# A three-layer interaction network in fp32: chunk 0's tiles picked on TensorE in fp32r parts, and field tiles that signal in twos

## The diff under test

Chunk 0's picking matmul becomes two fp32r matmuls that add up in PSUM: the 0/1 matrix (copied to fp32r by VectorE) with the high part of `own` and with its low part. VectorE makes all three ahead of its first product. Separately, the fields' second part is loaded by two transfers of 512 KB in place of one of 1 MB, and every two tiles have a semaphore of their own, so that a product waits for its two tiles alone.

```diff
-PART_LOADS = (4, 1)
+SPLIT_LOADS = (1, 1, 2, 1, 1)
+        own_hi = z1_hi[0:P0, 0, 0:CHUNK]
+        own_lo = z1_lo[0:P0, 0, 0:CHUNK]
...
         def fields_ready(eng, q, h):
-            eng.wait_ge(fields_here[h][q % PART_RINGS[h]], 16 * PART_LOADS[h] * (q // PART_RINGS[h] + 1))
+            ring = PART_RINGS[0]
+            eng.wait_ge(fields_here[h][q % ring], 16 * SPLIT_LOADS[h] * (q // ring + 1))
...
                 if h == 1:
-                    src = bass.AP(xf.tensor, first + 2 * h * GROUP_ROWS * ROW,
-                                  [[ROW, 2 * GROUP_ROWS], [0, Q // COPIES], [1, ROW]])
-                    sp.dma_start(slot[:, 0:ROW], src).then_inc(here, 16)
+                    for i in range(2):
+                        src = bass.AP(xf.tensor, first + 2 * h * GROUP_ROWS * ROW + i * (ROW // 2),
+                                      [[ROW, 2 * GROUP_ROWS], [0, Q // COPIES], [1, ROW // 2]])
+                        sp.dma_start(slot[:, i * (ROW // 2):(i + 1) * (ROW // 2)], src).then_inc(here[3 + i], 16)
                     return
...
-                    fields_ready(dve, q, int(t >= PARTS[1][0]))
+                    fields_ready(dve, q, t // SPLIT)
...
+            dve.wait_ge(pick_made, 3)
+            nc.vector.tensor_copy(pick_r[:, :], pick[:, :]).then_inc(pick_r_made, 1)
+            dve.wait_ge(own_here, 16 * len(ROWS0))
+            nc.vector.tensor_copy(own_hi, own[:, :]).then_inc(own_hi_made, 1)
+            dve.wait_ge(own_hi_made, 1)
+            nc.vector.tensor_tensor(own_lo, own[:, :], own_hi.bitcast(fp32), ALU.subtract).then_inc(own_lo_made, 1)
...
-                    pe.wait_ge(own_here, 16 * len(ROWS0))
-                    pe.wait_ge(pick_made, 3)
+                    pe.wait_ge(pick_r_made, 1)
+                    pe.wait_ge(own_hi_made, 1)
...
-                nc.tensor.matmul(expanded[t % len(expanded)][0:P0, :], pick[:, at:at + P0], own[:, :],
-                                 start=True, stop=True).then_inc(expanded_made, 1)
+                rows = expanded[t % len(expanded)][0:P0, :]
+                nc.tensor.matmul(rows, pick_r[:, at:at + P0], own_hi, start=True, stop=False)
+                if t == 0:
+                    pe.wait_ge(own_lo_made, 1)
+                nc.tensor.matmul(rows, pick_r[:, at:at + P0], own_lo, start=False, stop=True).then_inc(expanded_made, 1)
```

More of the change, by code:

```diff
@@ L88, in cin_kernel @@
         wl_sb = sb("wl_sb", [128, 6])
+        pick_r = sb("pick_r", [P0, P0 + SPT * SPT * (EXPANDED - 1)], fp32r)
         pick = sb("pick", [P0, P0 + SPT * SPT * (EXPANDED - 1)])
@@ L136, in cin_kernel @@
         shifted_here = [sem(f"shifted_here{k}") for k in range(PAIRS)]
-        fields_here = [[sem(f"fields{h}_{i}_here") for i in range(PART_RINGS[h])] for h in range(2)]
+        fields_here = [[sem(f"fields{h}_{i}_here") for i in range(PART_RINGS[0])] for h in range(SIDE)]
         z0_made = sem("z0_made")
@@ L152, in cin_kernel @@
         pick_made = sem("pick_made")
+        pick_r_made = sem("pick_r_made")
+        own_hi_made = sem("own_hi_made")
+        own_lo_made = sem("own_lo_made")
         expanded_made = sem("expanded_made")
@@ L243, in load_fields @@
                 ring = PART_RINGS[h]
-                slot, here = field_parts[h][q % ring], fields_here[h][q % ring]
+                slot = field_parts[h][q % ring]
+                here = [at[q % ring] for at in fields_here]
                 if q >= ring:
@@ L255, in load_fields @@
                                   [[ROW, 2 * GROUP_ROWS], [0, Q // COPIES], [1, ROW // 2]])
-                    sp.dma_start(slot[:, i * (ROW // 2):(i + 1) * (ROW // 2)], src).then_inc(here, 16)
+                    sp.dma_start(slot[:, i * (ROW // 2):(i + 1) * (ROW // 2)], src).then_inc(here[i], 16)
                 for i in range(2):
@@ L259, in load_fields @@
                                   [[ROW, GROUP_ROWS], [0, Q // COPIES], [1, ROW // 2]])
-                    sp.dma_start(slot[H * i:H * (i + 1), ROW:ROW + ROW // 2], src).then_inc(here, 16)
+                    sp.dma_start(slot[H * i:H * (i + 1), ROW:ROW + ROW // 2], src).then_inc(here[2], 16)
             load_own(0)
```

## The program it belongs to

```python
# x: 512 x 40 x 16, fp32; w0: 128 x (40*40), w1, w2: 128 x (64*40), wl: 1 x 192
prev, direct = x, []
for w, b in ((w0, b0), (w1, b1), (w2, b2)):
    wr = w.reshape(o, h, m)
    out = relu(einsum('bhd,bmd,ohm->bod', prev, x, wr) + b[None, :, None])
    prev = out[:, :64]
    direct.append(out[:, 64:])
y = concatenate(direct, axis=1).sum(-1) @ wl.T
```

## Where the time went without the edit

| what | value |
|---|---|
| time, median of 3 | 488.46 us |
| profiled execution | 489.11 us |
| its span | 487.3 us |
| granted TensorE clock | 1.00 |
| PE busy | 478.1 us (98%) |
| DVE busy | 443.5 us (91%) |
| POOL busy | 354.9 us (73%) |
| ACT busy | 318.1 us (65%) |
| DMA busy share, 10 to 20 us | 1.06 |
| DMA busy share, 55 to 60 us | 0.97 |
| fp32r matmuls of 512 columns, start to start | 0.23 us |
| PE busy in 110 to 140 us | 30.00 of 30.00 us |

### One profiled run, no edit

The page is one execution under the profiler, slowest core; times in us unless marked ns, Lnnn a source line. Parts: engine busy times, 40 slices in busy tenths (PEclk is TensorE's granted clock), DMA queues, the critical chain, the costliest instruction groups (busy, mean ns, idle before and its releaser), DMA issues.

```text
span 487.3 us, 6761 instructions
## 1 busy us (share of the span) xinstructions
PE 478.1 (98%) x2472; PEld 312.5 (64%) x2472; DVE 443.5 (91%) x333; ACT 318.1 (65%) x406; POOL 354.9 (73%) x155
## 2 busy tenths in 40 slices
PE   8999996999999999999999999999999999999998
PEld 3444564666776766677676667766666776667765
DVE  3687998999999999999999999999999999997777
ACT  1347386685966768596675959667595866759331
POOL 1070597988879698887969878796987879698710
DMA  7999963556535363653546465354555536041000
GB/s 213 260 248 237 235 213 111 162 188 189 189 115 203 103 214 124 189 189 111 190 117 192 147 189 186 102 200 123 160 178 184 181 99 192 1 140 77 0 1 0
DMA packets 23552, 74.95 MB, mean 154 GB/s; under 512 B 4191, under 2 KB 5456, under 8 KB 21472
## 3 DMA queue, kind: packets, MB, share of 16 engines
q1 hardware_dynamic: 22688, 74.13, 51.1%
q10 hardware_dynamic: 832, 0.40, 0.4%
HBM read 74.51 MB, written 0.00 MB: 153 GB/s over the span
## 4 chain that ended last, share of the span: by engine, by line
PE 78%; DMA 8%; DVE 4%; SPq 3%; issue 3%; ACT 2%; POOL 1%; DVEq 0%; ACTq 0%; POOLq 0%
PE acc L727 25%; PE acc L664 15%; PE acc L700 13%; PE acc L705 12%; PE acc L701 12%; DMA fields<-xf 5%; DVE z L334 4%; DMA w_raw<-w 2%; SPq L213 1%; POOL z_lo L481 1%; ACT prev L523 1%; SPq L256 1%; PE acc L691 1%; SPq L260 0%; ACT w_hi L633 0%
## 5 line engine op out<-in xcount | busy, mean ns | idle before, releaser
L481 POOL TENSOR_TENSOR z_lo<-z,z_hi 128x1024 fp32r<-128x1024 f32 x147 | 348.0, 2391 | 84.8 <-ACT z_hi L505 84.5
L334 DVE TENSOR_TENSOR z<-prev,fields 128x1024 f32<-128x1024 f32 (+2 forms) x224 | 365.5, 1672 | 31.4 <-ACT prev L517 16.5
L505 ACT CAST z_hi<-z 128x1024 fp32r<-128x1024 f32 x147 | 154.0, 1049 | 77.2 <-PE acc L705 38.3
L727 PE MATMUL acc<-z,w_sb 128*64 128x256 f32 x1280 | 141.7, 381 | 0.0
L700 PE MATMUL acc<-z_hi,w_hi 128*128 128x512 f32 x294 | 123.9, 421 | 3.1 <-ACT prev L523 3.1
L727 PEld LDWEIGHTS acc<-z,w_sb 128*64 128x64 f32 x1280 | 90.6, 137 | 49.9 <-issue 6.1
L701 PE MATMUL acc<-z_hi,w_lo 128*128 128x512 f32 x294 | 114.8, 390 | 0.0
L664 PE MATMUL acc<-z,w_sb 120*128 120x512 f32 x224 | 99.1, 592 | 0.0
L705 PE MATMUL acc<-z_lo,w_hi 128*128 128x512 f32 x294 | 91.2, 392 | 2.4 <-POOL z_lo L481 2.4
L523 ACT ACTIVATE prev<-acc,bias_sb 32x512 f32<-32x512 f32 x128 | 82.5, 644 | 2.5
L664 PEld LDWEIGHTS acc<-z,w_sb 120*128 120x128 f32 x224 | 42.5, 190 | 47.7 <-issue 46.0
(11 more groups left out here) (36 smaller groups left out, 62.1 us busy)
## 6 DMA issues: line engine op xcount, KB each, us to landing
shifted<-xs SPq DMA_DIRECT2D x45, 384.0 KB
fields<-xf SPq DMA_DIRECT2D x32, 512.0 KB, 5.4
fields<-xf SPq DMA_DIRECT2D x16, 1024.0 KB, 5.2
fields<-xf SPq DMA_DIRECT2D x32, 256.0 KB, 6.3
shifted<-xs SPq DMA_DIRECT2D x45, 96.0 KB
own<-xs SPq DMA_DIRECT2D x16, 192.0 KB
shifted<-xs SPq DMA_DIRECT2D x15, 192.0 KB
own<-xs SPq DMA_DIRECT2D x16, 48.0 KB
```

Source lines behind the costliest of these rows:

```text
L334: return nc.vector.tensor_tensor(z.rearrange("p (t n) -> p t n", n=CHUNK), prev[:, None, :].to_broadcast([128, b - a, CHUNK]), slot[:, at ...
L481: nc.gpsimd.tensor_tensor(z1_lo[:, slot, :], z1[:, slot, :], z1_hi[:, slot, :].bitcast(fp32), ALU.subtract).then_inc(z1_lo_made, 1)
L505: nc.scalar.copy(z1_hi[:, n % RING1, :], z1[:, n % RING1, :]).then_inc(z1_hi_made, 1)
L727: last = nc.tensor.matmul(acc[H * h:H * (h + 1), :], w2_sb[:, j * H:(j + 1) * H], z2[:, at:at + HALF], start=g == 0 and t == a, stop=g == ...
```

## On the chip

New time over old: 1.0089, so slower.

The changed kernel takes 494.12 us (median of 8 runs, 492.16 to 495.18). The kernel before, in the same comparison, takes 489.65 us (median of 8, 488.19 to 491.97). The ratio is 1.0089, 95% interval 1.0065 to 1.0112: slower by 0.9%. The profiled execution took 493.54 us, its span is 491.7 us, 4.4 us more than before.

A forecast was written before the change was run, and what follows sets the result against it. TensorE, without rest from about 110 us, was taken as the bound, so only the start could move the end: 488.46 - 0.3 (field signals) + 0.1 (extra issue), picks 0, gives 488.2 us, between 486.9 and 489.1.

The forecast's parts named there:

- the first: Full stretch from about 110 us: TensorE never rests, nothing there changes, so the end moves only by the start's gain or loss.
- the way of getting slower: Whole kernel: slower by over 0.2%, chance 0.08.
- The picks as two fp32r matmuls: Chunk 0's start: about 3.1 us less TensorE work, layer 0 ends 2 to 3 us earlier, 0 us kept behind w1.
- The finer field signals: Before 110 us: VectorE's 1.69 us wait goes; only TensorE's last gap, 0.33 us, lies behind VectorE, so 0.3 us counted.
- The extra issue ahead of w1's last transfers: Start: one more issue of about 0.6 us and smaller rows, behind a full queue; 0.1 us of loss counted.
- The rival that I named: Start: VectorE's earlier products bring ScalarE and GpSimd forward, 1.69 us kept whole, 486.8 us; faster by over 0.2%: 0.23.

## Review

### Why the prediction was wrong

The prediction was 488.2 us with a range to 489.1 us and no change that counts; the kernel came out at 494.12 us, 0.9% slower than before. The main cause is a side effect of a declaration: the new tile `pick_r` moved every tile declared behind it by 704 bytes, among them z1_hi and z1_lo, the high and low parts of layer 1's products, which left multiples of 128 bytes for odd multiples of 64. From there the fp32r matmuls that stream them follow one another more slowly, though no line of them changed. Six such matmuls take 1.40 us in place of 1.36 us, a chunk 29.00 us in place of 28.64 us, and 4.22 of the 4.4 us of longer span had come by 443 us, after a start that was level to 0.07 us. An unused tile of 704 bytes in the unchanged kernel brings the same 29.00 us (ratio 1.0111, 1.0071 to 1.0151); 64 more bytes in the changed kernel bring back 28.64 us (0.9979, 0.9935 to 1.0023), and so does the unused tile when z1_hi and all behind it are moved by 64 bytes more (1.002, 0.9989 to 1.0051).

Point by point:

- The step that failed is the first: from about 110 us on TensorE never rests, "and nothing in that stretch changes". The first half holds: TensorE is busy in all of it. The second does not: the addresses changed, and with them the pace of 60 fp32r matmuls in most chunks, 0.36 us a chunk. A stretch in which one engine is full has no slack at all, so the pace of each instruction in it counts in full, here through 12 chunks or so. I had read the new tile as work at the start and not as a shift of every tile declared behind it, and the way of getting slower did not occur among my cases at all; I gave it 8 in 100.
- The picks as two fp32r matmuls: I took 2 to 3 us off layer 0 of chunk 0 and kept none of it. Measured, its evacuation starts 1.55 us earlier (15.70 against 17.25 us), less than forecast, in part since TensorE now also waits 0.6 us for VectorE's sum of layer 0's weights. In two other profiles with the same work it starts 1.1 and 1.2 us earlier. None is kept: ScalarE's wait for w1 grew from 2.80 to 4.45 us. That nothing is kept was right, and so was the reason; the size of the head start was put too high.
- The finer field signals were to remove VectorE's wait of 1.69 us and with it TensorE's last gap, 0.33 us ahead of 110 us (the trace of the kernel before ends that gap, at 108.24 us, with an evacuation of ScalarE and not with a product). Both are gone in the profile of the changed kernel, but that does not show the signals to be the reason. With the old signals and unused tiles added, three profiles have waits of 4.45, 0.41 and 0 us for the fields and no gap of TensorE in 105 to 110 us; with the finer signals and the new picks, two more have 1.22 and 0 us. The 0.3 us that I counted can't be seen in any time: the whole change with its tiles in their old places has the ratio 1.0004 (0.9961 to 1.0048), the signals alone 0.9995 (0.9957 to 1.0032).
- The extra issue ahead of w1's last transfers: 0.1 us counted, and ScalarE's step behind them starts at 24.82 against 24.71 us. But this start moves by more from run to run: with the same transfers it was at 24.71, 25.54, 25.69 and 26.62 us in four profiles, so the agreement is no proof.
- The rival that I named, that the 1.69 us would be kept whole (486.8 us), did not come about either: the signals alone, with all tiles in their old places, took 489.82 us, against 489.64 us for the kernel before in the same comparison.

On alignment the Trainium skill, SBUF — State Buffer, section Operand start alignment, lets an fp32 operand start at any multiple of 4 bytes, and says of that rule: "This is about legality, not speed". The runs here agree: the kernel runs with these tiles at odd multiples of 64, and its fp32r matmuls come 6 ns, or 3%, later each.

What stays open: the places of z1_hi and z1_lo that cost nothing lie 0 and 768 bytes from the old one, the ones that cost lie 704 bytes from it, or 64 for z1_hi with 128 for z1_lo. That fits a grain of 128 bytes as well as one of 256. In the last case the matmuls that read z1_lo were slower too (232.4 ns from start to start in place of 227.0), which a grain of 128 explains only if a slow matmul holds up the next. The weights of these matmuls were never moved. Why TensorE is slower from there is not shown; ScalarE and GpSimd, which use the same tiles, are not the reason, as the step is 233 to 234 ns whichever of them works.

### What to carry to other kernels

A new tile moves all tiles declared behind it, so a small change at the start of a kernel can alter the pace of its main loop: put new tiles last, or pad them so that the moving operands of fp32r matmuls keep their place (a move by 768 bytes cost nothing here, by 704 it cost 1%). When a time moves and the waits do not, compare the mean ns of untouched groups and the distance between two marks of a full stretch in both traces; 5 to 8 ns on 882 matmuls are 1% of this kernel. And to judge a change of work by itself, time it once with every old tile in its old place.

### What the runs showed of the hardware

- With the moving tiles of layer 1's fp32r matmuls (128x512) 704 bytes from their old place, at odd multiples of 64 bytes, one starts about 233 ns after another in place of 227 ns (1.40 and 1.36 us for six, at a granted clock of 1.00). The fp32 matmuls did not care: layer 0's group (L664, later L684) takes 6.17 us and layer 2's (L727, later L747) 8.85 us on either side, though z0 and z2 moved by the same 704 bytes, and layer 1's plain fp32 matmuls on z1 have a mean of 596 ns in both.
- TensorE has a gap of 2.74 to 2.77 us that ends at 77 to 79 us in all eight profiled executions, and in six of them the granted clock fell below 1.00 for a few microseconds around its end (0.66 to 0.94 in stretches of 5 us), among them three with nothing but unused tiles added to the kernel before. In the changed kernel its cost is not seen behind it: two waits for GpSimd in the same place (0.60 and 0.66 us before) shrank, and layer 0's sums start 0.14 us later than before.
